# Four attention layers on one core: another order of TensorE's maxima, transpositions and value products

## What was changed

The order of the calls in TensorE's loop, the same for all four layers. The warm product between the maxima products of heads 6 and 7 goes. The maxima products of heads 7, 8 and 9 each come one step sooner, the second transposition stands ahead of the first value products in place of behind them, and the third ahead of the scores of head 6 in place of behind them. No other engine's program changes.

```diff
@@ -1017,16 +1017,15 @@
                 scores(l, 1)
                 turn_maxima(l, 0)
                 for_maxima(l, 6)
-                keep_warm(PC[1][:, :], 1)
+                for_maxima(l, 7)
                 if l == 2:
                     reg_scores(l, 0)
                 scores(l, 2)
-                for_maxima(l, 7)
+                for_maxima(l, 8)
                 scores(l, 3)
-                for_maxima(l, 8)
+                for_maxima(l, 9)
+                turn_maxima(l, 1)
                 values(l, 0)
-                turn_maxima(l, 1)
-                for_maxima(l, 9)
                 for_maxima(l, 10)
                 for_maxima(l, 11)
                 if l == 2:
@@ -1034,8 +1033,8 @@
                 scores(l, 4)
                 scores(l, 5)
                 values(l, 2)
+                turn_maxima(l, 2)
                 scores(l, 6)
-                turn_maxima(l, 2)
                 scores(l, 7)
                 values(l, 4)
                 scores(l, 8)
```

## The computation

```python
x = x + _L0_conv_ref(_gn(x), ...)   # relative position bias from the queries
x = x + _L1_conv_ref(_gn(x), ...)   # layer norm, rotary positions, two bias values, and an FFN of 768 behind it
x = x + _L2_conv_ref(_gn(x), ...)   # 7 x 7 neighbourhood mask, 16 register keys
x = x + _L3_conv_ref(_gn(x), ...)   # relative position bias from the queries

# inside each
q, k, v = (qkv[0], qkv[1], qkv[2])
attn = jnp.einsum('bqd,bkd->bqk', q * scale, k)
attn = attn + bias.reshape(B * nh, N, N)
attn = jax.nn.softmax(attn, axis=-1)
out = jnp.einsum('bqk,bkd->bqd', attn, v)
return out @ proj_w + proj_b
```

## The kernel as it stood

| quantity | before |
|---|---|
| median of 3 runs | 189.93 us (189.32 to 191.83) |
| the profiled execution's own time | 191.16 us |
| span of its profile | 189.3 us |
| mean granted TensorE clock | 0.982 of full speed |
| TensorE matmuls busy | 172.7 us, 91% of the span |
| TensorE weight loads busy | 108.6 us, 57% |
| VectorE busy | 93.7 us, 50% |
| ScalarE busy | 67.8 us, 36% |
| share of TensorE in the chain that ended last | 77% |
| stretch of the attention loop with its projection, layer 0 | 28.3 to 47.4 us, granted clock 1.00 |
| the same of layers 1, 2 and 3 | 73.2 to 91.3, 123.1 to 146.5, 166.9 to 185.9 us, granted clock 1.00 |

### Its profile

One profiled execution on the slowest core, in us unless ns is written; L12 is line 12 of the kernel. 1 busy time (PEld: TensorE's weight loads), 2 busy tenths in 40 slices (PEclk: granted clock), 3 DMA queues, 4 the chain that ended last, 5 costly groups with the idle time before them and its releaser, 6 DMA issues.

```text
span 189.3 us, 2784 instructions
## 1 busy us (share of the span) xinstructions
PE 172.7 (91%) x1035; PEld 108.6 (57%) x1045; DVE 93.7 (50%) x240; ACT 67.8 (36%) x141; POOL 34.3 (18%) x58
## 2 busy tenths in 40 slices
PE   7899949999869999999999988999999899999992
PEld 2578616655334676665438745665556387656651
DVE  3452718745745497666350054274433723366662
ACT  2153203771012222783146402246570032317830
POOL 7922068408960000005000000000000000000000
PEclk9999699999969999999999999999999999999999
DMA  5999958991262044000000000620000008600001
GB/s 134 256 246 178 228 152 223 277 264 6 12 137 29 3 134 117 0 0 3 0 0 0 0 3 0 187 64 0 3 0 0 0 26 217 160 16 3 0 0 42
DMA packets 11388, 14.78 MB, mean 78 GB/s; under 512 B 3296, under 2 KB 8704, under 8 KB 11360
## 3 DMA queue, kind: packets, MB, share of 16 engines
q1 hardware_dynamic: 7680, 12.17, 26.4%
q0 software_dynamic: 3248, 2.05, 7.1%
q10 hardware_dynamic: 448, 0.39, 0.7%
HBM read 8.05 MB, written 0.20 MB: 44 GB/s over the span
## 4 chain that ended last, share of the span: by engine, by line
PE 77%; DVE 9%; ACT 5%; DMA 4%; issue 3%; SPq 1%; POOL 0%; DVEq 0%; POOLq 0%
PE PC L887 12%; PE RING L864 9%; PE RING L768 8%; PE PB L901 6%; DMA QS<-RL 4%; PE RING L823 4%; PE PB L768 3%; PE PB L786 3%; PE RING L979 3%; PE RING L1064 3%; PE PA L1070 3%; PE PC L786 3%; PE RING L981 2%; PE PA L956 2%; PE PC L801 2%
## 5 line engine op out<-in xcount | busy, mean ns | idle before, releaser
L768 PE MATMUL RING<-WARM 128*128 128x512 bf16 x129 | 35.5, 408 | 1.9 <-POOL WARM L325 1.3
L496 ACT ACTIVATE PR<-RING 128x512 f32<-128x512 f32 x48 | 26.8, 588 | 8.8 <-PE RING L864 8.7
L887 PE MATMUL PC<-PR,VX 128*32 128x256 f32 x192 | 24.9, 385 | 0.0
L768 PEld LDWEIGHTS RING<-WARM 128*128 128x128 bf16 x135 | 13.0, 105 | 15.6 <-issue 3.7
L690 DVE TENSOR_REDUCE NM<-RING 128x2 fp32r<-128x512 f32 (+1 forms) x32 | 19.9, 652 | 4.0 <-PE RING L823 4.0
L864 PE MATMUL RING<-QS,KS 128*128 128x256 f32 x96 | 20.3, 310 | 1.0 <-ACT QS L489 0.8
L864 PEld LDWEIGHTS RING<-QS,KS 128*128 128x128 f32 x96 | 13.7, 188 | 10.4 <-issue 7.0
L690 DVE TENSOR_REDUCE NM<-PB 128x2 fp32r<-128x512 f32 (+1 forms) x16 | 10.5, 656 | 16.2 <-PE PB L823 16.0
L887 PEld LDWEIGHTS PC<-PR,VX 128*32 128x32 f32 x192 | 9.1, 109 | 8.6 <-ACT PR L496 1.3
L697 DVE STREAM_TRANSPOSE TURNED_U<-PC 128x256 f32<-128x256 f32 x12 | 5.4, 450 | 17.2 <-PE PC L887 9.8
L489 ACT ACTIVATE QS<-PA 4x512 fp32r<-4x512 f32 x20 | 11.2, 577 | 4.5 <-PE PA L839 4.3
(11 more groups left out here) (156 smaller groups left out, 260.7 us busy)
## 6 DMA issues: line engine op xcount, KB each, us to landing
WQKV<-in_w SPq DMA_DIRECT2D x2, 576.0 KB, 7.7
WO<-in_wo SPq DMA_DIRECT2D x4, 288.0 KB, 9.9
QS<-QHL SPq DMA_DIRECT2D x6, 192.0 KB, 6.2
W<-in_ff SPq DMA_DIRECT2D x2, 576.0 KB, 8.1
WQKV<-in_w SPq DMA_DIRECT2D x2, 432.0 KB, 7.3
KS<-in_hot POOLq DMA_DIRECT2D x4, 192.0 KB, 9.7
KS<-KH SPq DMA_DIRECT2D x4, 192.0 KB, 5.9
QS<-RH SPq DMA_DIRECT2D x4, 192.0 KB, 4.8
```

The costliest lines, as they stand in the source:

```text
L496: A(PR[:, h % NPR, :], exponents(l, h)[:, :], ACT.Exp).then_inc(sem("probs"), 1)
L768: M(bank, WARM[:, 0:P], WARM[:, :], start=True, stop=True)
L887: ins = M(columns(h), VX[:, k, h, :], PR[:, h % NPR, k * T:(k + 1) * T], start=(k == 0), stop=(k == 1 and l != 2))
```

## Forecast, written ahead of the run

TensorE, 91% busy, was taken to bound the four attention loops. About 0.42 us each in layers 0, 1 and 3 plus 0.8 in layer 2 gave about 2.1 us off 189.93: 187.9 us, range 186.7 to 189.2.

## On the chip

The kernel now needs 1.1% less time.

The ratio of the time after to the time before is 0.9893, 95% interval 0.9854 to 0.9932: 1.07% faster. On the 189.93 us of the prediction that is 187.9 us. The medians of the 20 executions of each kernel are 189.52 and 190.63 us. The ratio is taken over those executions of each kernel that lie within 1.5% of its fastest (14 of 20 before, 10 of 20 after), and so it is not the ratio of these medians, which lie 0.6% apart; the means of all twenty lie 1.2% apart.

What follows compares the result with a forecast made beforehand.

Steps and rivals of the forecast that it cites:

- one maxima pair: Layers 0, 1 and 3, behind head 2's scores: head 7's product fills the warm product's place, one pair fewer follows, about 0.24 us gained.
- a lost wait ahead of them: Ahead of head 4's scores: with the second transposition about 1 us earlier, the score weights' idle 0.18 us goes.
- one larger wait in layer 2: Ahead of the second register scores: the 0.55 us wait for both copies goes; with the shorter pair, 0.75 to 0.8 us.
- The third transposition: Moved ahead of head 6's scores: only trades places with work of the same length, so it was given nothing.
- The claim that ScalarE absorbs the delay: ScalarE idles 0.56 us before its last two exponentials, so a somewhat later exponential of head 6 can be absorbed.
- The warm product: Before head 2's scores, layer 0: takes 0.39 us, fills idle time; with head 7's product there instead, the 0.25 us wait stays.
- The other side: Transpositions wait for VectorE, head 6's later exponential delays the last value products: 0.5 us lost per layer, about 191.9 us.

## Afterwards

### Why the prediction was right

The prediction summed two terms for a layer without register keys, one maxima pair (the two matmuls of a head) fewer on the way to head 4's scores (0.24 us) and a lost wait ahead of them (0.18 us), and one larger wait in layer 2; 2.1 us in sum, 187.9 us. The four attention loops lost 2.22 us, and the measured ratio of 0.9893 (0.9854 to 0.9932) gives 187.9 us. That the two agree to the tenth is luck, since the interval runs from 187.2 to 188.6 us and terms that were too small by 0.06 us stand against one of 0.06 to 0.08 us that was left out. The loops bear the sum out better: layers 0, 1 and 3 lost 0.41, 0.48 and 0.48 us where 0.42 was forecast for each, layer 2 lost 0.85 us where 0.8 was.

- **The main cause.** The second transposition now stands ahead of the first value products, with head 7's maximum ready for it because head 7's product has moved up. ScalarE's two copies of the transposed maxima then run beside the value products, and head 4's scores, or the register scores in layer 2, no longer wait for them. Layer 1's loop fell from 16.21 to 15.73 us and layer 2's from 20.60 to 19.75 us, where the wait of 0.55 us ahead of the second register scores is gone.
- **The two moves are one.** The prediction wrote them as two gains that add up. In layer 1 they don't exist apart: with the maxima products advanced and the transpositions left in place, layer 1's loop took 16.21 us, as before, because head 4's scores wait for the copies and the saved pair only lengthened that wait. With the second transposition alone moved it took 16.49 us, slower, because TensorE then stood waiting for VectorE's maximum of head 7. With both and the third transposition left in place it took 15.66 us. The sum was right since it assumed both at once, and the text did say that VectorE would be in time because head 7's product comes earlier too. Layer 2 differs in part: the maxima products alone left its loop at 20.59 us, the second transposition alone took it from 20.60 to 20.30, and both together to 19.74.
- **The wait's price was low by a quarter.** The prediction took it as 0.18 us, the idle time of the weight loads ahead of head 4. In the chain the loss was in the scores behind it: four matmuls of heads 4 and 5 took 0.71 us with the wait and 0.47 us without, 0.24 us. The Trainium skill, "TensorE: Matmul & The Clock Gate", section "Architectural detail: the array is 16× 32×32, not 1× 128×128", says that TensorE's queue can pull weight loads ahead of matmuls in flight. The trace agrees: after the change the weights for head 4 load from 79.23 us while the maxima products ahead of them run until 79.51 us, and before it the load began at 80.50 us, 0.03 us ahead of its own matmul. Before the change the wait for ScalarE's copy took that overlap away.
- **The third transposition was given nothing and cost a little.** With it put back behind head 6's scores and the rest of the change kept, layer 1's loop took 15.66 us in place of 15.73, in two executions of each; with it alone moved, 16.27 in place of 16.21. In layer 2 neither made a difference. Its move delays head 6's exponential, which ScalarE's program has ahead of the copy, and the copy for head 8 comes just too late. The claim that ScalarE absorbs the delay was off by 0.06 to 0.08 us.
- **The warm product was not on the path.** Put back behind head 7's maxima product, it left layer 1's loop at 15.75 us. The prediction had it fill idle time, and kept the wait of 0.25 us ahead of head 2's scores, which measured 0.24 us.
- **The other side did not come.** The feared wait of the closer transpositions for VectorE is real, but it came only where head 7's product was left in its old place (the 16.49 us above). With it moved VectorE is in time by very little: in layer 1 the maxima of heads 7 and 8 run from 76.67 to 78.00 us, so that head 7's ends near 77.3 us (an estimate, half of the two), and the transposition's weights load from 77.41 us.

What stays open is the scatter of whole times: versions with each loop within about 0.1 us of the others' gave ratios from 0.978 to 0.990, the lowest of them from two to four executions each, so whole times alone would not have told them apart.

### What to carry to other kernels

When a consumer waits for a round trip through two other engines (here maximum, transposition, copy), shortening the work in front of it can gain nothing until the round trip's first instruction is issued earlier, and issuing that earlier can gain nothing until its own input is: here the one alone left a loop of 16.21 us as it was, the other alone made it 0.28 us longer, and both took 0.55 us off it. Move the whole chain of producers, and put independent work behind it that covers the round trip (here value products and two heads' maxima products, 1.66 us, over copies of 1.05 us). Count a wait on TensorE by how much longer the matmuls behind it take, beside the idle time shown ahead of them, and check each reorder against the fixed order of the other engines' programs.

### What the runs showed of the hardware

The first product over the whole array behind value products, which fill 32 of its columns, took about 0.2 us more than elsewhere, whether a transposition or a maxima product came first: the transposition takes 0.37 us directly behind value products and 0.17 behind a maxima product, the maxima products of two heads take 0.67 us behind value products and 0.47 elsewhere. Moving work across value products therefore moved this cost on to another instruction and didn't remove it. Whether the change of width makes it, or a weight load of 0.19 us that is no longer hidden, the rows don't tell apart.

A head's two matmuls of 256 columns keep a spacing of 0.24 us in an unbroken stream, although their two weight loads take 0.19 us each. Loads over all 128 rows thus ran beside the matmuls before them; behind a wait for another engine the two took longer, 0.47 us for head 2's scores.
